# A recommendation model on one core: four groups of sums in flight, table stores and z copies on ScalarE, and the last products in three bank pairs

### Which function is being tuned?

```python
x = dense_x
for W, b in bot:                       # 13 -> 512 -> 256 -> 64
    x = relu(x @ W.T + b)
E = vmap(lambda tab, ix: tab[ix].sum(axis=1), in_axes=(0, 1), out_axes=1)(emb_tables, sparse_idx)
Tcat = concatenate([x[:, None, :], E], axis=1)        # 27 vectors of 64 for each sample
Z = einsum('bim,bjm->bij', Tcat, Tcat)
li, lj = tril_indices(27, k=-1)
h = concatenate([x, Z[:, li, lj]], axis=1)            # 415 numbers
for i, (W, b) in enumerate(top):       # 415 -> 512 -> 256 -> 1
    h = h @ W.T + b
    h = sigmoid(h) if i == last else relu(h)
```

### Which lines change?

The ring of summed groups goes from 3 to 4, and the memory for it comes from placing the ring of raw table parts in `vec`, whose zeroing moves behind the split. ScalarE issues the stores of the split tables, copies all four samples of z, and in the last kept unit of each stage copies three of the four count banks. In the last span (groups 14 and 15) the products go to three pairs of banks in turn, so that only the fourth turn waits for a copy, the z copies are shared half and half by ScalarE and VectorE, and the x part of the top layer precedes the wait for z. The planned times change, and stage 0 asks only for the sums of the first octet. The spans and the number of transfers stay.

```diff
@@ constants
-SUMS_RING = 3
+SUMS_RING = 4
...
-ACT_SAMPLES, DVE_SAMPLES = (0, 1, 2), (3,)
-US_HEAD, US_PAIR, US_SPLIT, US_STEP, US_DENSE, US_MARGIN = 6.0, 10.1, 15.0, 6.6, 30.0, 14.0
+ACT_SAMPLES, DVE_SAMPLES = (0, 1, 2, 3), ()
+US_HEAD, US_PAIR, US_SPLIT, US_STEP, US_DENSE, US_MARGIN = 6.0, 10.1, 18.0, 6.4, 30.0, 14.0
@@ schedule
+    last_of_stage = {end - 1 + blocks for begin, end in zip(units_before, units_before[1:]) if end > begin}
     first_halves = 2 * MOST_KEPT
+    units_per_half = blocks * SPANS[0][0]
...
     def z_shares(g, turn, samples, other):
-        if g == groups - 1:
-            samples = samples[:2] + other[:max(0, 2 - len(samples))]
+        if span_of[g] == len(spans) - 1:
+            samples = samples[:2] or other[:2]
...
-        at = max(at, US_HEAD + US_PAIR * fetch_end[g])
+        at = max(at, US_HEAD + US_PAIR * (fetch_end[g] - 3))
         for stage in range(STAGES):
             landed = int((at - US_HEAD - US_MARGIN) / US_PAIR)
-            landed_at_stage.append(min(max(landed, fetch_end[g]), len(fetches)))
+            needed = fetch_end[g] - (tables - kept_of[span_of[g]]) // 2 + len(octets[0]) if stage == 0 else fetch_end[g]
+            landed_at_stage.append(min(max(landed, needed), len(fetches)))
@@ memory
-        raw = sb("raw", [P, RAW_RING, PART, dim])
...
         vec = sb("vec", [P, lanes // 2, Q])
+        raw = vec.rearrange("p a b -> p (a b)")[:, 0:RAW_RING * PART * dim].rearrange("p (n c d) -> p n c d", n=RAW_RING, d=dim)
...
-        count_ps = [ps(f"count_ps{n}", [P, 2, 512]) for n in range(2)]
+        count_ps = ps("count_ps", [P, 4, 512])
@@ helpers
-        def z_from(r, q):
-            return work_ps[r * Q:(r + 1) * Q, :, r * Q + q:r * Q + columns:4].rearrange("p (h n) j -> p j h n", h=2)
-
-        def counts_to(v, half):
+        def z_bank(g, turn):
+            if span_of[g] < len(spans) - 1:
+                return work_ps
+            banks = (count_ps[:, 0:2, :], count_ps[:, 2:4, :], kept_ps[:, :, :])[turn % 3]
+            return banks.rearrange("p a (b c) -> p (a b) c", c=P)
+
+        def z_from(bank, r, q):
+            return bank[r * Q:(r + 1) * Q, :, r * Q + q:r * Q + columns:4].rearrange("p (h n) j -> p j h n", h=2)
+
+        def counts_to(v, begin, end):
             i, j = divmod(v, blocks)
-            first = lookups_block * j + 2 * EIGHT * half
-            return counts[:, i % 2, :, first:first + 2 * EIGHT].rearrange("p c (q b) -> p q c b", q=2)
-
-        def counts_from(half):
-            return count_ps[half][:, :, 0:mask_columns].rearrange("p q (c b) -> p q c b", b=EIGHT)
+            first = EIGHT * (4 * j + begin)
+            return counts[:, i % 2, :, first:first + EIGHT * (end - begin)].rearrange("p c (q b) -> p q c b", b=EIGHT)
+
+        def counts_from(begin, end):
+            return count_ps[:, begin:end, 0:mask_columns].rearrange("p q (c b) -> p q c b", b=EIGHT)
+
+        def act_banks(v):
+            return 3 if v in last_of_stage else 2
@@ SyncE: store_half and its calls are taken out
-            def store_half(k):
-                sp.wait_ge(low_made, parts * (k + 1))
-                sp.dma_start(split_rows[k], table[:, k % 2, :, :].rearrange("p c d -> p (c d)")).then_inc(split_out[k % 2], 16)
@@ ScalarE
-                act.activation(counts_to(v, 0), counts_from(0), ACT.Copy).then_inc(low_copied, 1)
+                act.activation(counts_to(v, 0, act_banks(v)), counts_from(0, act_banks(v)),
+                               ACT.Copy).then_inc(low_copied, 1)
...
+            def store_half(k):
+                act.wait_ge(low_made, parts * (k + 1))
+                act.dma_start(split_rows[k], table[:, k % 2, :, :].rearrange("p c d -> p (c d)")).then_inc(split_out[k % 2], 16)
...
                     for r, q in copies:
-                        last = act.activation(z_to(turn, r, q), z_from(r, q), ACT.Copy)
+                        last = act.activation(z_to(turn, r, q), z_from(z_bank(g, turn), r, q), ACT.Copy)
...
                 kept_units(unit, unit + 1)
+                if r == 0:
+                    store_half(k)
@@ VectorE
-                dve.tensor_copy(counts_to(v, 1), counts_from(1)).then_inc(high_copied, 1)
+                dve.tensor_copy(counts_to(v, act_banks(v), 4), counts_from(act_banks(v), 4)).then_inc(high_copied, 1)
...
-                    if n == 0:
+                    if n == 0 and copies:
                         dve.wait_ge(z_done, turns * g + turn + 1)
                     for r, q in copies:
-                        last = dve.tensor_copy(z_to(turn, r, q), z_from(r, q))
-                last.then_inc(z_copied_dve, 1)
+                        last = dve.tensor_copy(z_to(turn, r, q), z_from(z_bank(g, turn), r, q))
+                if copies:
+                    last.then_inc(z_copied_dve, 1)
...
-            dve.memset(vec[:, :, vectors:Q], 0.0)
...
-                due = max(summed_to, int(((unit + 1) * US_SPLIT / blocks + US_SPLIT - US_MARGIN) / US_PAIR))
+                due = max(summed_to, int(((unit + 1) * US_SPLIT / units_per_half + US_SPLIT - US_MARGIN) / US_PAIR))
                 sum_lookups(summed_to, due)
                 summed_to = due
+            dve.memset(vec[:, :, vectors:Q], 0.0).then_inc(consts_set, 1)
@@ TensorE
             def gram(g, turn):
+                last_span = span_of[g] == len(spans) - 1
                 if turn == 0:
                     pe.wait_ge(placed_low, 2 * g + 2)
                     pe.wait_ge(placed_high, 2 * g + 2)
-                else:
+                elif not last_span:
                     pe.wait_ge(z_copied_act, turns * g + turn)
-                    pe.wait_ge(z_copied_dve, turns * g + turn)
+                elif turn == turns - 1:
+                    pe.wait_ge(z_copied_act, turns * g + 1)
+                    pe.wait_ge(z_copied_dve, turns * (g - spans[-1][0]) + 1)
...
             def top1(g):
-                pe.wait_ge(z_copied_act, turns * (g + 1))
-                pe.wait_ge(z_copied_dve, turns * (g + 1))
+                if span_of[g] < len(spans) - 1:
+                    pe.wait_ge(z_copied_act, turns * (g + 1))
                 for m in range(kt1):
                     pe.matmul(work_ps[:, m, :], tw0x_sb[:, m * P:(m + 1) * P], x_sb[:, :], start=(m == 0), stop=False,
                               skip_group_check=True)
+                if span_of[g] == len(spans) - 1:
+                    pe.wait_ge(z_copied_act, turns * (g + 1))
+                    pe.wait_ge(z_copied_dve, turns * (g - spans[-1][0] + 1))
```

More of the change, by code:

```diff
@@ L55, in dlrm_kernel @@
     assert 2 * dim == P and vectors <= Q and CHUNKS * P >= rows_per_table
-    assert sum(size for size, _ in SPANS) == groups and SPANS[0] == (1, MOST_KEPT)
+    assert sum(size for size, _ in SPANS) == groups and SPANS[0][1] == MOST_KEPT
     h1, h2 = bw0.shape[1], bw1.shape[2]
@@ L301, in _ @@
                 load_part(b)
-                if b >= parts + RAW_RING - 1 and (b - RAW_RING + 1) % parts == 0:
-                    store_half((b - RAW_RING + 1) // parts - 1)
                 if b == 3 * parts:
@@ L311, in _ @@
                     sp.dma_start(tb2_sb[:, :], tb2.rearrange("(a n) -> a n", a=1)).then_inc(top_loaded, 16)
-            store_half(first_halves - 1)
             for n in range(2):
@@ L432, in _ @@
             for unit in range(units_before[0]):
-                k, r = divmod(unit, blocks)
+                k, r = divmod(unit, units_per_half)
                 kept_units(unit, unit + 1)
+                if r == 0:
+                    store_half(k)
                 if k + 1 < first_halves:
-                    split_parts(k + 1, parts * r // blocks, parts * (r + 1) // blocks)
+                    split_parts(k + 1, parts * r // units_per_half, parts * (r + 1) // units_per_half)
             act.wait_ge(top_loaded, 16 * 7)
@@ L652, in count_block @@
                     rows = slice(q * Q, (q + 1) * Q)
-                    last = pe.matmul(count_ps[q // 2][:, q % 2, 0:mask_columns], lo_mask[rows, m % 2, slot, :],
+                    last = pe.matmul(count_ps[:, q, 0:mask_columns], lo_mask[rows, m % 2, slot, :],
                                      code_mask[rows, v % MASK_RING, :], start=True, stop=True)
@@ L736, in gram @@
                         four = vec[half * dim:(half + 1) * dim, b:b + 4, :]
-                        last = pe.matmul(work_ps[:, 4 * half + n, :].rearrange("p (b j) -> p b j", b=4)[:, :, 0:columns],
+                        last = pe.matmul(z_bank(g, turn)[:, 4 * half + n, :].rearrange("p (b j) -> p b j", b=4)[:, :, 0:columns],
                                          four.rearrange("p b i -> p (b i)"), four[:, :, 0:columns], start=True, stop=True)
@@ L794, in _ @@
             for unit in range(units_before[0]):
-                k, r = divmod(unit, blocks)
+                k, r = divmod(unit, units_per_half)
                 kept_units(unit, unit + 1)
                 if k + 1 < first_halves:
```

(4 more changed lines are left out.)

### Where does the old version spend its time?

How to read it: one execution, slowest core, us unless ns; L and a number is a source line. 1 busy time by engine, 2 the same in 40 slices (tenths; PEclk the granted TensorE clock), 3 DMA queues, 4 the chain that set the end, 5 groups by cost and what they waited for, 6 DMA issues and landing times.

```text
span 1750.0 us, 34782 instructions
## 1 busy us (share of the span) xinstructions
PE 1371.6 (78%) x13592; PEld 1049.8 (60%) x13592; DVE 1301.8 (74%) x2467; ACT 883.6 (50%) x1692; POOL 1274.6 (73%) x1353
## 2 busy tenths in 40 slices
PE   3666768898888988888897878888887868889514
PEld 1333446676766767676676767766676757667414
DVE  6677777878788787878878786777878777886223
ACT  3455545646456464554646473645555445463302
POOL 7777657677777777777777777777777777777770
PEclk9778779999999999999999999999999989999656
DMA  5766766444234334234334242324544444452110
GB/s 179 274 216 219 252 211 229 170 169 138 88 133 138 100 121 137 89 132 137 101 120 138 83 138 83 134 86 138 180 150 139 138 137 152 179 188 88 27 27 3
DMA packets 69114, 243.17 MB, mean 139 GB/s; under 512 B 26734, under 2 KB 37758, under 8 KB 59597
## 3 DMA queue, kind: packets, MB, share of 16 engines
q1 hardware_dynamic: 25348, 196.10, 30.1%
q0 software_dynamic: 43008, 44.13, 10.5%
q10 hardware_dynamic: 598, 0.73, 0.1%
HBM read 211.95 MB, written 28.91 MB: 138 GB/s over the span
## 4 chain that ended last, share of the span: by engine, by line
POOL 36%; PE 24%; issue 16%; DVE 16%; DMA 6%; ACT 3%; SPq 0%; POOLq 0%; DVEq 0%; ACTq 0%
POOL fetched L340 36%; PE kept_ps L671 12%; DVE counts L476 7%; PE count_ps L653 4%; DMA raw<-in_kept_rows 4%; PE work_ps L749 2%; PE work_ps L737 2%; DVE sums L484 2%; DVE raw L490 1%; DVE vec L528 1%; DVE table L495 1%; DVE code_mask L468 1%; PE work_ps L681 1%; DVE z L538 1%; ACT table L368 1%
## 5 line engine op out<-in xcount | busy, mean ns | idle before, releaser
L340 POOL DMA_INDIRECT fetched<-in_emb,row_ids x1344 | 1273.1, 947 | 433.6 <-issue 405.3
L360 ACT ACTIVATE counts<-count_ps 128x784 bf16<-128x784 f32 x640 | 527.4, 824 | 618.2 <-PE count_ps L653 601.8
L671 PE MATMUL kept_ps<-table,counts 128*128 128x192 bf16 x7840 | 803.1, 256 | 7.6 <-DVE table L495 5.3
L671 PEld LDWEIGHTS kept_ps<-table,counts 128*128 128x128 bf16 x7840 | 649.2, 101 | 134.9 <-issue 130.0
L476 DVE CAST counts<-count_ps 128x784 bf16<-128x784 f32 x640 | 622.6, 973 | 118.2 <-PE count_ps L653 101.5
L653 PE MATMUL count_ps<-code_mask,lo_mask 32*128 32x392 bf16 x2560 | 235.0, 346 | 143.3 <-DVE counts L476 120.9
L653 PEld LDWEIGHTS count_ps<-code_mask,lo_mask 32*128 32x128 bf16 x2560 | 78.1, 91 | 266.6 <-issue 245.0
L468 DVE TENSOR_SCALAR code_mask<-ramp,kept_code 128x392 bf16<-128x392 f16 x640 | 217.5, 340 | 0.0
L417 ACT ACTIVATE z<-work_ps 32x56 f32<-32x56 f32 x752 | 192.5, 256 | 28.8 <-PE work_ps L737 17.6
L484 DVE TENSOR_REDUCE sums<-fetched 128x128 f32<-128x512 f32 x168 | 172.1, 1032 | 40.9 <-DMA fetched<-in_emb,row_ids 39.1
L737 PE MATMUL work_ps<-vec 64*128 64x112 f32 x1024 | 84.2, 310 | 65.5 <-DVE z L538 38.5
(11 more groups left out here) (55 smaller groups left out, 571.6 us busy)
## 6 DMA issues: line engine op xcount, KB each, us to landing
table<-split_rows SPq DMA_DIRECT2D x60, 2352.0 KB
split_rows<-table SPq DMA_DIRECT2D x12, 2352.0 KB, 9.4
fetched<-in_emb,row_ids POOLq DMA_INDIRECT x1344
raw<-in_kept_rows SPq DMA_DIRECT2D x84, 224.0 KB, 3.1
tw0z_sb<-in_tw0z SPq DMA_DIRECT2D x1, 1792.0 KB
row_ids<-in_sparse_idx SPq DMA_DIRECT2D x1, 660.0 KB, 9.1
bw_sb<-in_bw ACTq DMA_DIRECT2D x1, 512.0 KB
tw_sb<-in_tw SPq DMA_DIRECT2D x1, 512.0 KB
```

The costliest lines, as they stand in the source:

```text
L340: pool.indirect_dma_start(out=fetched[:, n % FETCH_RING, t, l, :], out_offset=None, in_=emb_rows, in_offset=bass.IndirectOffsetOnAxis(ap=r ...
L360: act.activation(counts_to(v, 0), counts_from(0), ACT.Copy).then_inc(low_copied, 1)
L671: last = pe.matmul(kept_out(at), counts[:, i % 2, c, :], table[:, k % 2, c, :], start=(at % 2 == 0 and h == 0 and c == 0), stop=(h == 1 an ...
```

### What were the times without the change?

| | before |
|---|---|
| time, median of 3 (range) | 1754.4 us (1751.63 to 1757.19) |
| profiled execution: time / span | 1751.77 us / 1750.0 us |
| busy PE / DVE / ACT / POOL | 1371.6 / 1301.8 / 883.6 / 1274.6 us |
| indirect transfers on POOL | 1,344, mean 947 ns |
| chain that ended last, by engine | POOL 36%, PE 24%, issue 16%, DVE 16%, DMA 6%, ACT 3% |

### What was predicted before the run?

POOL's gathers were taken as the bound. From 1754.4 us, 22 us of early stalls and 10.6 us of tail were subtracted, giving 1721.8; the forecast was 1721 us, range 1712 to 1738.

### What happened to the run time?

The edit saved 0.66% of the run time.

The changed kernel took 1742.49 us (median of five runs, 1740.67 to 1745.17) against 1754.4 us: the ratio is 0.9934 with a 95% interval of 0.9918 to 0.995. It is faster, by 12 us where 33 were forecast (1721 us), and lies above the forecast range of 1712 to 1738 us. The profiled execution has a span of 1739.3 us. VectorE's busy time fell from 1301.8 to 1175.7 us, ScalarE's rose from 883.6 to 993.1, POOL's stayed (1274.6 and 1276.2).

The account below looks back on a forecast made before the run.

Parts of the forecast that it names:

- What bounds the kernel: Whole kernel: POOL's 1,344 gathers bound it, their number unchanged; only POOL's standing still and the tail can be won.
- The early stalls: First span and group 0: POOL waits 27.2 us for VectorE's late sums; some 22 us expected back.
- the three reasons: For the 22 us: planning 18 us per half table, not 15; stores leaving the loads' queue; a fourth summed group.
- The tail: After POOL's last transfer: an earlier octet copy saves 2.1 us, products on three bank pairs 8.5; together 10.6 us.
- after 400 us the products have slack against the gathers: Groups after 400 us: ScalarE's longer z copies, about 1 us more each turn, cost nothing in the sum.
- The rival named: ScalarE's added 1 us lies bare in four turns of 14 groups, POOL waits 56 us: about 1800 us; slower 0.03.

### Why was the prediction wrong: the late stalls that ScalarE's copies brought?

**The main cause.** The change moved the fourth sample of every z copy from VectorE to ScalarE. That made groups 6 to 11 about 8 us longer each, VectorE's sums came late behind them, and POOL, which bounds the kernel, stood still for 21.6 us. With those copies shared again, and everything else of the change kept, the kernel took 1718.4 us in place of 1742.5 (0.9821 of the kernel before measured beside it, for 0.9934), and POOL's waits for VectorE's sums fell from 23.4 to 1.5 us. So the kernel gained about 24 us at its start and 10 at its end, and lost about 22 again in the middle. A second addition to ScalarE, the copy of a third count bank in each stage, worked the same way: with it alone taken out the kernel took 1724.4 us.

**What bounds the kernel: right.** The prediction took the 1,344 gathers on POOL as the bound, and what can be won as POOL's standing still and the tail. Every run fits: where POOL waits under 2 us and the chain of products keeps up, the time is 1718.4 us with the new tail and 1728.4 with the old one.

**The early stalls, 22 us expected back: right, but only one of the three reasons counts.** The kernel before, with nothing but the planned time of a half table raised from 15 to 18 us, took 1728.4 us against 1752.3, 23.8 us less, and POOL waited 1.5 us. The fourth group of sums was not needed for that. Nor was the store's move to ScalarE's queue: in the stretch of the split, loads of table parts landed after 3.1 us (median) before the change and 3.2 after it, ScalarE waited 28.4 and 27.4 us for them, and the first transposes began at 267 us before and at 271 after. The Trainium skill, "DMA: Bandwidth & Descriptors", section "Issuing engines are not separate DMA queues", says that transfers started by different engines run on the same 16 DMA engines and interleave; by that rule a move of the store frees no bandwidth, and this trace agrees (3.1 and 3.2 us).

**The tail, 10.6 us expected: right.** (One product of 2.05 us and four copies of 2.14 add up to 10.6, not the 10.8 put down; the slip is small.) From POOL's last transfer to the end of the span it took 41.9 us before (1708.05 to 1750.0) and 32.6 after (1706.69 to 1739.3), 9.3 less. The kernel with the z copies shared and the kernel with the split's plan alone, both free of stalls, differ by 10.0 us.

**The step that failed: "after 400 us the products have slack against the gathers".** The prediction judged ScalarE's added 1 us in each of the four turns of a group to be hidden there, put nothing for it in the sum, and gave a slower kernel 0.03. For the third count bank, 0.33 us more in each turn (1.15 for 0.82), it had no term at all. Two things were missed.

First, ScalarE is on the path in the turns of groups 6 to 11. These carry 32 kept units, four to a turn, and each unit costs ScalarE one count copy and a quarter of the z copies: 0.82 + 1.07 us with four samples, 0.82 + 0.80 with three, while TensorE, where it does not wait, starts a new unit every 1.52 us. Between 900 and 1,320 us the products waited 28.1 us for the z copies, all of it for ScalarE, where before they had waited 16.1 us, 10.0 of it for VectorE. With the waiting the clock fell, and that cost more than the waiting. In group 9 TensorE's granted clock was 1.00, all of 2.4 GHz, from 1,193 to 1,203 us; TensorE then waited 1.77 us for the z copies, and from 1,203 to 1,213 us the clock was 0.83, part of the time at the lower level of 1.2 GHz. The 56 z products of the top layer took 8 us or more for 6.4 in four of these six groups. From the top layer of group 8 to that of group 11 it took 262.4 us for 238.2: the same 2,130 recorded matmuls kept TensorE busy 216.2 us at a mean clock of 0.91, where before it was 198.1 us at 0.99, and 6.1 us were added idle time. With the z copies shared again these were 196.8 us and 0.99. So the top layers of groups 8 to 11 came 86 to 88 us apart, against 78 to 80 before. Groups 2 to 5, with 48 units each, hid the added copies (102 to 106 us, against 105 to 107 before): six units share them, 0.53 or 0.80 us of z copies beside a count copy of 0.82.

Second, that TensorE finishes its groups faster than the rows are gathered (80 us against 100 to 110) was not slack yet. The split had left it behind, with group 0 in its top layer at 347 us though its last gather was issued by 104. The groups of 80 us were how it caught up, and before the change it had done so only at about 1,407 us, where the chain of waits goes to a gather. At 88 us a group it was still 33 us later than before in group 10 (1322 for 1290 us), while POOL was 21 us earlier (the last gather of group 10 ended at 1,177 us for 1,198).

VectorE turned that lag into stalls. Its sums stand at fixed places in its order, chosen by planned times, so when the groups run late, sums whose rows have landed wait behind count copies and relus of a stage that TensorE has not yet reached: one of them stood behind the relu of group 10's top layer, for which VectorE waited 10.06 us. The Trainium skill, "PSUM — Partial Sum Buffer", section "Engine vs sequencer instructions", calls the queues of ScalarE, VectorE and GpSimdE strictly first in, first out; the trace agrees, with POOL idle 21.6 us in five waits between 1,320 and 1,490 us, each ended by a sum, while VectorE was only 58 to 64 us busy in 100.

That it was the order, and not a lack of time on VectorE, the fitted plan shows: with the z copies still on ScalarE and the sums placed by the group lengths measured, POOL waited 1.8 us. The time then was 1729.0 us and not 1718.4, since the longer chain became the limit: POOL ended at 1684.4 us, but VectorE finished group 15's x only at 1688.1.

**The rival named: right in kind, wrong in odds and size.** It said that ScalarE's added 1 us would lie bare in four turns of 14 groups, make the sums fall behind and POOL wait 56 us. The path was this one, without the lower clock in it. Only six of the groups showed it; from the top layer of group 5 to that of group 11 it took 46.7 us longer (531.3 for 484.6), and POOL waited 21.6 us. That the ring of eight pairs took up the rest is a reading, not measured.

**What stays open.** The copies of three count banks, made on ScalarE in the last unit of each stage, also contribute: without them alone the kernel took 1724.4 us and POOL waited 7.8 us, with the groups still 85 to 89 us long. How the loss would divide between the two is not a sum, since either change alone removes most of the waits. Why the clock fell was not isolated: it was 0.99 over groups 8 to 11 with the z copies shared, and 0.90 with them on ScalarE and two count banks in every unit, so it goes with the z copies, but no run changed the waiting alone.

### What carries over to other kernels?

Before work is moved to the engine with more idle time, count what it does in the stage where the next step waits for it; a share of 50% over the whole run can be a full engine there. Count as well what added waiting may do to TensorE's clock: here the longer matmuls cost three times the added idle time. A chain that runs faster than its feed has slack only once it has caught up, so compare when each group is reached with when its data landed. Where an engine's fixed order rests on planned times, every change of stage length needs the plan refitted: here one constant was worth 24 us, and groups 8 us longer took nearly as much away.

### What did the runs show of the hardware?

Four small copies out of PSUM (32 by 56) cost ScalarE 1.05 to 1.07 us, more than one copy of a 128 by 784 block with 0.82 us, though they move 7,168 elements in all and the block 100,352. VectorE needs about the same for such a small copy (2.14 us for eight, 0.27 each), so moving such a copy does not shorten it.

Over three groups of the same work, 2,130 recorded matmuls kept TensorE busy 198.1 us at a mean granted clock of 0.99 (kernel before) and 216.2 us at 0.91 (changed kernel): nearly in inverse proportion.
